# The second value block of a gated delta layer's inputs: projected once and convolved by VectorE, in a new order of four engines

## The diff under test

The second value block, now called `L`, is no longer convolved by TensorE. TensorE projects it with one unsplit product of 512 columns (`project`); ScalarE copies the result, scaled by the last tap (`first_tap`); VectorE adds the three other taps by shifted multiply-adds from the accumulator bank, with the border to the group before in small operations of 1 to 3 columns (`taps_of`); ScalarE applies SiLU in place (`last_silu`). The order of all four lists is new: rows of groups 2 and 3 are normed, scaled and turned earlier, the decays start before group 2's key product, and GpSimd takes the keys' roots after all row norms. The blocks' accumulator banks are assigned anew (`BANKS`), with a wait of its own for each (`wait_bank`). Everything outside the stage stays, but for one more small load (`convw`).

```diff
@@ -1407,27 +1407,51 @@
...
-        th = sb("th", [P, CHANNELS, GW])
+        th, tails = sb("th", [P, CHANNELS + 1, GW]), sb("tails", [P, 2, CONV - 1])
...
-
-        K, V, Q = 0, 1, 3
+        TB, AB, GATE, QB, KB, VB = 2, 3, (2, 3), 4, 5, (6, 7)
+        BANKS = (1, 0, QB) * (GROUPS - 1) + (1, 0, 1, 0)
+
+        K, V, L, Q = 0, 1, 2, 3
         OWN = OWN_GROUP
-        JOBS = [(g, c) for g in range(GROUPS) for c in ((K, Q, V, V + 1) if g == OWN else (K, V, V + 1))]
+        JOBS = [(0, K), (0, L), (0, V)] + [(g, c) for g in range(1, OWN) for c in (L, K, V)] + [(OWN, c) for c in (L, K, Q, V)]
+        SILUS = [j for j in JOBS if j[1] != L]
 
         def job(g, c):
 
             return JOBS.index((g, c))
+
+        def made(g, c):
+
+            return SILUS.index((g, c)) + 1
+
+        def bank(g, c):
+
+            return psum[:, BANKS[job(g, c)], :]
+
+        def rows_at(g, n):
+
+            return CHANNELS if n == 1 and g % 2 else V + n
+
+        def wait_bank(pe, n):
+
+            if BANKS[n] in BANKS[:n]:
+
+                g, c = JOBS[n - 1 - BANKS[:n][::-1].index(BANKS[n])]
+                if c == L:
+                    pe.wait_ge(taps_done, g + 1)
+                else:
+                    pe.wait_ge(s2_ready, made(g, c))
 
         def parts(g):
 
@@ -1508,6 +1532,26 @@
                         psum[:, bank, :].rearrange("p (n k) -> p n k", k=KD),
                         rq[:, columns_of(c)].unsqueeze(2).to_broadcast([P, 16, KD]), ALU.mult).then_inc(k_used, 1)
 
+                def taps_of(g):
+
+                    dve.wait_ge(first_ready, g + 1)
+                    rows, out = bank(g, L), th[:, rows_at(g, 1), :]
+                    if g < OWN:
+                        v.tensor_scalar(tails[:, g % 2, :], rows[:, GW - CONV + 1:], M.keep[:, g + 1:g + 2], None, ALU.mult)
+                    for i in (2, 1, 0):
+                        n = CONV - 1 - i
+                        ins = v.scalar_tensor_tensor(out[:, n:], rows[:, 0:GW - n], M.convw[:, i:i + 1], out[:, n:], ALU.mult, ALU.add)
+                        if i or g:
+                            chain.link(ins)
+                    if g:
+                        for i in (2, 1, 0):
+                            n = CONV - 1 - i
+                            ins = v.scalar_tensor_tensor(out[:, 0:n], tails[:, (g - 1) % 2, i:], M.convw[:, i:i + 1], out[:, 0:n],
+                                                         ALU.mult, ALU.add)
+                            if i:
+                                chain.link(ins)
+                    ins.then_inc(taps_done, 1)
+
                 def all_ab():
 
                     dve.wait_ge(ab_ready, GROUPS)
@@ -1517,27 +1561,31 @@
                 v.memset(parts(0)[:, :, 0:CONV - 1].bitcast(F32), 0.0).then_inc(halo_ready, 1)
                 low(0)
                 halo(1)
+                finish(2)
                 rows_of(1)
-                finish(2)
                 finish(3)
+                taps_of(0)
+                rows_of(2)
                 low(1)
                 halo(2)
+                rows_of(3)
                 sums(0)
-                rows_of(2)
-                rows_of(3)
-                norm(0)
                 low(2)
                 halo(3)
+                taps_of(1)
+                norm(0)
                 sums(1)
+                low(3)
+                taps_of(2)
+                all_ab()
                 norm(1)
-                low(3)
+                decays.vector_first(dve, chain)
                 sums(2)
-                all_ab()
-                decays.vector_first(dve, chain)
+                decays.vector_series(dve, chain)
                 norm(2)
-                decays.vector_series(dve, chain)
                 decays.vector_terms(chain, (15, 13, 11, 9, 7, 5, 3, 1))
                 decays.vector_second(dve, chain)
+                taps_of(OWN)
                 sums(OWN)
                 sums(OWN, Q)
                 norm(OWN)
@@ -1578,13 +1626,13 @@
                 g_.memset(fac[:, 0:16], float(KD) ** -0.5).then_inc(consts, 1)
                 g_.memset(fac[:, 16:32], 1.0).then_inc(consts, 1)
                 pool.wait_ge(consts, 2)
+                first.group(pool, 2)
                 second_norm(1)
-                first.group(pool, 2)
                 first.group(pool, 3)
+                second_norm(2)
+                second_norm(3)
                 deviations(0)
-                second_norm(2)
                 deviations(1)
-                second_norm(3)
                 deviations(2)
                 deviations(OWN)
                 deviations(OWN, Q)
@@ -1630,11 +1678,23 @@
                 def silu(g, c):
 
                     act.wait_ge(conv_ready, job(g, c) + 1)
-                    if g and c in (V, V + 1):
+                    if g and c == V:
                         act.wait_ge(values_turned, g)
                     elif g and c == K:
                         act.wait_ge(keys_turned, g)
-                    a_.activation(th[:, c, :], psum[:, CONVB[job(g, c) % 2], :], ACT.Silu).then_inc(s2_ready, 1)
+                    a_.activation(th[:, c, :], bank(g, c), ACT.Silu).then_inc(s2_ready, 1)
+
+                def first_tap(g):
+
+                    act.wait_ge(conv_ready, job(g, L) + 1)
+                    if g > 1:
+                        act.wait_ge(values_turned, g - 1)
+                    a_.activation(th[:, rows_at(g, 1), :], bank(g, L), ACT.Copy, scale=M.convw[:, CONV - 1:CONV]).then_inc(first_ready, 1)
+
+                def last_silu(g):
+
+                    act.wait_ge(taps_done, g + 1)
+                    a_.activation(th[:, rows_at(g, 1), :], th[:, rows_at(g, 1), :], ACT.Silu).then_inc(last_ready, 1)
 
                 def gates():
 
@@ -1662,40 +1722,44 @@
 
                 whole(0)
                 silu(0, K)
+                first_tap(0)
                 row_squares(1)
                 silu(0, V)
                 scale_rows(1)
-                silu(0, V + 1)
+                last_silu(0)
                 high(1)
                 whole(1)
+                row_squares(2)
                 squares(0)
+                first_tap(1)
+                scale_rows(2)
+                silu(1, K)
                 values(0)
-                silu(1, K)
-                row_squares(2)
-                silu(1, V)
-                scale_rows(2)
-                silu(1, V + 1)
+                row_squares(3)
                 high(2)
                 whole(2)
+                last_silu(1)
+                silu(1, V)
+                scale_rows(3)
                 squares(1)
-                row_squares(3)
+                first_tap(2)
                 values(1)
-                silu(2, K)
-                scale_rows(3)
-                silu(2, V)
                 high(3)
                 whole(3)
-                silu(2, V + 1)
+                silu(2, K)
+                last_silu(2)
+                silu(2, V)
+                decays.scalar_first(act)
                 squares(2)
+                first_tap(OWN)
                 gates()
-                decays.scalar_first(act)
+                silu(OWN, K)
                 values(2)
-                silu(OWN, K)
+                last_silu(OWN)
                 silu(OWN, Q)
                 squares(OWN)
+                squares(OWN, Q)
                 silu(OWN, V)
-                squares(OWN, Q)
-                silu(OWN, V + 1)
                 decays.scalar_last(act)
                 values(OWN)
 
@@ -1715,17 +1779,13 @@
                 def convolve(g, c, part):
 
                     n = job(g, c)
-                    out, cols = psum[:, CONVB[n % 2], :], slice(c * P, (c + 1) * P)
+                    out, cols = bank(g, c), slice(c * P, (c + 1) * P)
                     if part == 0:
                         if c == K:
                             pe.wait_ge(halo_ready, g + 1)
                             if g:
                                 pe.wait_ge(high_ready, g)
-                        if n == 1:
-                            pe.wait_ge(hT_ready, 1)
-                        if n >= 2:
-
-                            pe.wait_ge(s2_ready, n - 1)
+                        wait_bank(pe, n)
                         for i in range(CONV):
                             for side in (taps.high, taps.low):
                                 nc.tensor.matmul(out, side[:, i, cols], parts(g)[:, 0, i:i + GW],
@@ -1738,6 +1798,13 @@
                                                    start=False, stop=(i == CONV - 1))
                         ins.then_inc(conv_ready, 1)
 
+                def project(g):
+
+                    pe.wait_ge(hT_ready, g + 1)
+                    wait_bank(pe, job(g, L))
+                    nc.tensor.matmul(bank(g, L), M.wkvq[:, L * P:(L + 1) * P], hT[:, g % 2, :], start=True, stop=True)\
+                        .then_inc(conv_ready, 1)
+
                 def both(g, c):
 
                     convolve(g, c, 0)
@@ -1764,7 +1831,7 @@
 
                 def turn_keys(g, c=K):
 
```

(46 more changed lines are left out.)

## What the kernel has to compute

```python
h = _layernorm(x, ln1_g, ln1_b)
h = _rmsnorm(h, rms_in_w)
q = _causal_conv_silu(h @ Wq, conv_q_w).reshape(b, t, H, Kd)   # H 4, Kd 32
k = _causal_conv_silu(h @ Wk, conv_k_w).reshape(b, t, H, Kd)
v = _causal_conv_silu(h @ Wv, conv_v_w).reshape(b, t, H, Vd)   # Vd 64
q = _l2norm(q) * Kd ** (-0.5)
k = _l2norm(k)
g = -jnp.exp(A_log) * jax.nn.softplus(h @ Wa + dt_bias)
beta = jax.nn.sigmoid(h @ Wb)
# _causal_conv_silu(x, w): y[t] = x[t-3] w0 + x[t-2] w1 + x[t-1] w2 + x[t] w3, then SiLU
```

## The kernel as it stood

| what | value |
|---|---|
| time, median of 3 runs | 734.46 us (733.34 to 748.79) |
| the profiled execution: time, and span of its slowest core | 734.08 us, 732.3 us |
| PE, DVE, ACT, POOL busy over the span | 82%, 70%, 62%, 26% |
| the stage of the change, first operation (VectorE's border memset) to last (VectorE's `gd_dec`) | 479.8 to 541.2 us |
| in 499 to 510 us: PE, DVE, ACT, POOL busy | 9.88, 2.52, 6.84, 5.48 of 11 us |
| in 510 to 521 us: the same | 8.57, 2.97, 4.22, 2.25 of 11 us |
| in 521 to 537 us: the same | 14.62, 8.49, 8.89, 7.30 of 16 us |

### Profiler output for the unedited kernel

The page is one execution under the profiler, slowest core; times in us unless marked ns, Lnnn a source line. Parts: engine busy times, 40 slices in busy tenths (PEclk is TensorE's granted clock), DMA queues, the critical chain, the costliest instruction groups (busy, mean ns, idle before and its releaser), DMA issues. The chain is left out here.

```text
span 732.3 us, 14708 instructions; the slowest of 8 cores (727.5 to 732.3 us)
## 1 busy us (share of the span) xinstructions
PE 598.7 (82%) x5633; PEld 489.8 (67%) x5633; DVE 512.0 (70%) x1240; ACT 452.7 (62%) x1069; POOL 187.4 (26%) x241
## 2 busy tenths in 40 slices
PE   0795779999985959999999999888864737667896
PEld 0764669989885648787787778666743636545675
DVE  3678867877755787767778876954469982356795
ACT  1264566767732455888888888755567942234894
POOL 0366740000003473111101110346151010023640
PEclk9997989999995885999999999989988577866998
DMA  4170030000000700311101110000000001051111
GB/s 102 38 199 0 14 101 2 0 1 2 0 2 8 225 1 0 119 58 57 40 19 58 58 57 1 0 1 1 0 3 3 5 4 33 4 174 30 45 43 44
DMA packets 23574, 28.50 MB, mean 39 GB/s; under 512 B 3592, under 2 KB 17744, under 8 KB 22224
## 3 DMA queue, kind: packets, MB, share of 16 engines
q1 hardware_dynamic: 20960, 26.73, 11.8%
q10 hardware_dynamic: 2544, 0.83, 0.5%
HBM read 25.11 MB, written 2.44 MB: 38 GB/s over the span
## 5 line engine op out<-in xcount | busy, mean ns | idle before, releaser
L931 DVE TENSOR_TENSOR ffn_hl<-ffn_hf,ffn_hh 128x512 fp32r<-128x512 f32 x160 | 121.8, 794 | 46.5 <-ACT ffn_hh L1046 44.6
L1040 ACT ACTIVATE ffn_hf<-psum,b1T 128x512 f32<-128x512 f32 x160 | 108.7, 687 | 29.2 <-PE psum L75 26.1
L1046 ACT ACTIVATE ffn_hh<-ffn_hf 128x512 fp32r<-128x512 f32 x160 | 95.6, 623 | 0.0
L75 PE MATMUL psum<-ffn_xh,ffn_w1l 128*128 128x512 f32 x160 | 64.7, 405 | 0.0
L75 PE MATMUL psum<-ffn_xh,ffn_w1h 128*128 128x512 f32 x152 | 62.5, 411 | 2.1 <-DVE ffn_hl L931 2.0
L605 DVE TENSOR_TENSOR attn_pTl<-psum,attn_pTh 128x512 fp32r<-128x512 f32 x64 | 42.4, 684 | 30.2 <-ACT attn_pTh L701 30.2
L75 PE MATMUL psum<-ffn_hh,ffn_w2l 128*128 128x512 f32 x160 | 63.0, 394 | 0.0
L75 PE MATMUL psum<-ffn_hh,ffn_w2h 128*128 128x512 f32 x152 | 61.0, 401 | 1.2 <-DVE ffn_hl L931 1.2
L75 PE MATMUL psum<-ffn_xl,ffn_w1h 128*128 128x512 f32 x152 | 60.8, 400 | 0.0
L75 PE MATMUL psum<-ffn_hl,ffn_w2h 128*128 128x512 f32 x152 | 59.5, 391 | 0.0
L701 ACT ACTIVATE attn_pTh<-psum 128x512 fp32r<-128x512 f32 x64 | 36.7, 598 | 30.3 <-PE psum L767 30.1
(11 more groups left out here) (466 smaller groups left out, 1538.2 us busy)
## 6 DMA issues: line engine op xcount, KB each, us to landing
ffn_coef_rows<-coef_scratch SPq DMA_DIRECT2D x8, 1024.0 KB, 5.2
gd_expert_w<-in_L_ffn_w_dram SPq DMA_DIRECT2D x9, 256.0 KB, 7.0
expert_w<-in_L_ffn_w_dram SPq DMA_DIRECT2D x2, 1024.0 KB, 11.7
expert_w<-in_L_ffn_w_dram SPq DMA_DIRECT2D x8, 256.0 KB, 5.2
ffn_coef_rows<-coef_scratch SPq DMA_DIRECT2D x8, 256.0 KB, 3.3
X<-in_x_dram SPq DMA_DIRECT2D x4, 256.0 KB, 6.4
tap_highs<-attn_tap_high SPq DMA_DIRECT2D x4, 256.0 KB, 2.4
tap_lows<-attn_tap_low SPq DMA_DIRECT2D x4, 256.0 KB, 2.9
```

The source lines that it names most:

```text
L75: ins = pe_nc.tensor.matmul(out, a, b, start=(start and n == 0), stop=(stop and n == 2), skip_group_check=skip)
L931: nc.vector.tensor_tensor(hl[:, n % 2, c, :], hf[:, c, :], hh[:, n % 2, c, :].bitcast(F32), ALU.subtract)\
L1040: nc.scalar.activation(hf[:, c, :], psum[:, HB[c], :], ACT.Relu, bias=W.b1T[:, e * FC + c:e * FC + c + 1]).then_inc(hf_ready, 1)
L1046: nc.scalar.activation(hh[:, n % 2, c, :], hf[:, c, :], ACT.Copy).then_inc(hh_ready, 1)
```

## Expected

The prediction took a chain of waits between engines, not one full engine, as the bound. The stage was to end at about 549.5 instead of 541.2, 8 us later, less 1 us for order error: 741.5 us, range 734 to 748.

## On the chip

The kernel now needs 1.6% more time.

The kernel takes 745.63 us with the change (median of 9 runs) against 733.92 us (10 runs): a ratio of 1.016, 95% interval 1.0147 to 1.0174, which is 1.6% slower. The profiled execution took 746.6 us; its slowest core spans 744.8 us, and VectorE is busy for 523.0 us instead of 512.0.

A forecast was written before the change was run, and what follows sets the result against it.

The forecast's parts named there:

- the two waits: On TensorE's path: the third turn waits for ScalarE's last group 1 activation; the own query convolution waits for the last taps.
- TensorE is relieved of about 7 us: TensorE in the stage: four convolved blocks removed, 11.2 us, four projections added, 4 us in all.
- VectorE gets 11 us more: VectorE: three passes over 512 elements a group at 0.75 us, with border terms about 2.8 us a group.
- The third turn (of group 3's rows) comes at about 508, after some 6 us of idle TensorE: TensorE: turn follows ScalarE's last group 1 activation, behind VectorE's taps; own key convolution begins near 522, saving used up.
- The query convolution waits for the last taps, behind group 2's key product and the decay terms: Own group, in the projection's bank: decay terms end at 531.7, plus 2.8 us of taps, so it starts at 534.5.
- The stage ends 8 us later: End of the stage, after convolution, activation, sums, roots, closing products and decays: about 549.5 instead of 541.2.
- The 1 us taken off: Whole forecast: 1 us subtracted from the 8 us for error in the order.
- The strongest way to the other side, 730 us: Taps and rows interleave without the third-turn stall; group 2 and decays move up 7 us, last-taps stall vanishes: 730 us.

## Review

### Why the prediction was right, and where its sizes were off

The prediction said 741.5 us (734 to 748), 8 us slower. The time was 745.63 us, 11.7 us slower than 733.92. The direction and the two waits were right; the size was two thirds of what was measured, and the range was wide enough to hold a cost that the sum left out, TensorE's clock. The main cause of the outcome is the new order of the engines' lists: TensorE waits behind taps that stand late, and runs at a lower clock after it has waited. With two lines moved, the own group's taps ahead of group 2's key product and the scaling of group 3's rows ahead of a SiLU that waits for taps, the stage fell from 75.7 to 63.3 us, against 61.35 us before the change, and the whole kernel to 1.0039 times the time before (1.0015 to 1.0062), with all of VectorE's new work in place. The cost of the clock, 5.6 us by the kernel with filled waits (below), overlaps with these 12.4 us and does not add to them.

**TensorE is relieved of about 7 us: held, and the gain never reached the end.** Four convolved blocks of 2.8 us went and four projections came, two of 1.02 us as forecast and two, at the lower clock, of 2.05 and 1.91. The own group's key convolution began 42.0 us into the stage before and 46.4 us after, where the prediction had 42.2 (522 - 479.8), and 42.1 us with both lines moved. Even then the relief is used up: TensorE waits 1.9 us for the first turn, 1.4 us for the third and 2.6 us for a key product that stands behind taps, and for 5.3 us after that its granted clock is 0.51.

**VectorE gets 11 us more: held.** It is busy for 523.0 us instead of 512.0. This price is paid only in part. With two of the three taps left out, 7.1 us less work, the stage fell by 3.7 us in the change's own order. With the two lines moved it did not fall in the median core (63.7 us, against 63.3 with all taps); among cores whose clock fell at the same place it was 0.5 to 1.2 us shorter.

**The third turn (of group 3's rows) comes at about 508, after some 6 us of idle TensorE: the wait held, the time was late.** The wait was 6.27 us. The turn stood 31.1 us into the stage (511.58 - 480.46), where the prediction's 508 is 28.2. With TensorE's waits filled by 66 products that nobody reads, which kept its clock up, it was 28.9.

**The query convolution waits for the last taps, behind group 2's key product and the decay terms: held.** TensorE was idle for 9.50 us, until the taps ended. Moving these taps ahead of the key product and the terms, one line, shortened the stage by 8.1 us, to 67.65 us. The own taps themselves took 3.1 us for the 2.8 us forecast.

**The stage ends 8 us later: the term that was mis-sized is TensorE's clock, which the sum left at its full level.** The prediction's stage was 549.5 - 479.8 = 69.7 us (its terms give 549.4, with 3.4 us for each of the two roots); the measured one is 75.7. TensorE's products of 512 columns started every 0.43 us, the pace of 1.2 GHz, in group 1's key convolution (six of eight cores, two of them for part of it) and in the own query convolution (all cores, most of its first pass), and every 0.23 us, that of 2.4 GHz, in the other convolutions but the first block's (cores 0 and 6 lost some 0.8 us once more behind the own query's first pass); before the change, too, all but the first block ran at 0.23. The turns and the projection behind the third turn's wait also took longer, 1.11 and 1.91 us for 0.66 and 1.02. TensorE had been idle for 1.85 us and then done short turns ahead of the first, and idle for 9.5 us ahead of the second. With the waits filled the stage was 70.1 us, 5.6 us shorter, with lists, banks and waits otherwise unchanged; so the clock is worth 5.6 us, and with it at its full level, as in the sum, the forecast of 69.7 us is off by 0.4.

The Trainium skill, TensorE: Matmul & The Clock Gate, under "What's actually happening", gives this clock two levels, set by how busy TensorE has lately been, and calls the count of products that run at the lower level after a start "run-variable". This trace agrees with the two levels, in the starts 0.43 and 0.23 us apart. Here the count varies within one run, from core to core: cores 0 and 6 held the upper level through group 1's keys and ended the stage at 74.5 and 74.6 us, against 76.0 to 76.2 us on the four that lost it for the whole first pass.

**The 1 us taken off, and what came back.** The prediction took 1 us off its 8 for error in the order, without a reason from a row. The stage grew by 14.4 us, the whole by 11.7 (medians of all runs; 12.7 between the two profiled executions' median cores). What follows the stage was 1.2 us shorter, in the scan. No run isolates why, and it stays open; that it brought the time nearer to the forecast is luck.

**The strongest way to the other side, 730 us,** needed taps and rows interleaved without the stall at the third turn. The kernel with both lines moved comes close to that condition and took 735.7 to 737.4 us. The relief went into other waits and the clock, and the decays on VectorE, now behind the own taps, end at 53.1 us of the stage instead of 51.2, which sets the sums of the own keys and so the end. One wait is left to try: the taps of group 1 stand behind the low part of group 2, for which VectorE idled 7.55 us in the changed kernel while the taps' input lay ready. Whether moving them reaches 730 us no run shows.

The Trainium skill, Trainium Architecture — The Big Picture, under "Inside one NeuronCore", says that the engines run in parallel, each with its own instruction stream, and meet only through semaphores. This case shows the other half of it: the place in each list decides what a semaphore makes an engine wait for, 9.50 us here for 3.1 us of work.

### What to carry to other kernels

Work taken from a busy engine and given to one with idle time is paid for by place more than by amount: follow the first consumer of the moved result, and ask what stands ahead of its producer in that producer's own list, and which of it waits for a third engine. A wait that opens on TensorE can cost twice, once for itself and once for the products behind it at half clock: here waits of 1.1 and 1.6 us before the change cost no clock, one of 1.85 us did on most cores, and those of 6.3 and 9.5 us did on all. A few unread products in the gap tell the two shares apart, and moving one line tells placement from work.

### What the hardware showed that was not expected

More work made the stage shorter: 66 unread products of 512 columns took 5.6 us off it, with the granted clock at 1.00 instead of 0.91, 0.88 and 0.63 in the three middle stretches, and nothing else in the lists changed.

The fall of the clock after the short wait is not the same from core to core. With the same program and nearly the same wait before the first turn (1.85 us, 2.0 on two cores), group 1's key convolution was at half pace, for all or part of its first pass, on six cores and at full pace on two in the changed kernel, on seven and one with the own taps moved, on three and five with both moves, and at half pace on all eight with one tap in the change's own order. Before the change it was at full pace on all eight, and with the waits filled as well. Where cores differ so, the stage spreads by 1.7 us and more between them (74.5 to 76.2 us; 64.6 against 67.5 to 67.9 us with the own taps moved), while the kernel with filled waits agreed to 0.2 us on all eight.
